# A four-layer transformer kernel: new instruction orders on all engines, fourteen zero products in place of 264

## The edit

All four order lists are replaced. In `PE_TEXT` no `Z` entry is left except a first `Z606`, so with the 8 of `IDLE_FIRST` 14 zero products remain, all at the head. At the head, too, ScalarE casts one weight chunk, not two, before the first hidden states; VectorE does the first two steps of the silu (its sigmoid) right after the first normalisation; and GpSimd sets the constant columns of the value tiles before it subtracts the first weight chunk. Every piece of the computation remains. The lists are shown here by their first lines; the rest is reordered in the same way.

```diff
-EARLY_CHUNKS = 2
+EARLY_CHUNKS = 1
...
 PE_TEXT = """
-Z616 qa000 ka001 ka012 xa003 ya004 qa105 ka100 ya011 xa102 ka113 qa015 Sa0042 ya101 ya110 qa113 va012 va115 xa113
-Sa2002 va001 xa013 Ta004 Ta100 Ta202 Z605 Ta303 va104 Sa4002 Wa003 Wa101 Ra003 Ta400 Sa0142 Ra101 Z601 Ta505 Oa00
...
-Z606 Rh005 fi011 Oh00 fi114 Z704 Hi0002 Z701 Oi01 Oi11 Oi21 fi005 Oi31 fi101 Z606 Oi00 Hj0140 Oi10 Z203 Oi20 Oi30
-qj012 kj015 vj011 Z707 Hj0004 Z710 kj002 vj005 qj001 Z603 Sj2104 Sj4021 Z610 Tj215 Tj313 Sj0004 Tj402 Z602 Wj115
...
+Z606
+qa000 ka001 ka012 xa003 ya004 qa105 ya010 ka101 xa102 ka113 qa015 Sa0041 ya100 ya112 qa113 va011 Sa2045 xa113
+va111 xa014 va000 Ta003 Ta102 Ta204 va100 Ta305 Sa4032 Wa004 Ra000 Ta404 Wa103 Sa0151 Oa00 Ra100
...
+Wh105 Rh003 fi015 Oh00 fi111 Hi0002 Oi01 Oi11 Oi21 fi003 Oi31 fi105 Oi00 Hj0110 Oi10 Oi20 Oi30
+kj012 vj013 qj015 Hj0001 kj002 qj005 vj003 Sj2101 Sj4025 Tj214 Tj313 Sj0001 Tj404 Tj505
...
 DVE_TEXT = """
-qa00 ka00 ka01 ya00 xa00 qa10 Ya00 ya01 xa10 Ya01 ka10 ka11 Ma10 qa01 ya10 ya11 qa11 Ya11 va01 Ya10 xa11 Ma00 Ma20
+qa00 ka00 ka01 xa00 ya00 qa10 Ya00 ya01 ka10 Ya01 xa10 ka11 Ma10 Ma00 qa01 ya11 qa11 ya10 Ma20 va01 Ya10 xa11 Ya11
...
@@ vector
-            def silu():
+            def sigmoid():
                 dve.wait_ge(silu_exp, 1)
                 nc.vector.tensor_scalar(cond[:, 1], cond[:, 1], 1.0, None, ALU.add).then_inc(silu_step, 1)
                 dve.wait_ge(silu_step, 1)
                 nc.vector.reciprocal(cond[:, 1], cond[:, 1]).then_inc(silu_step, 1)
+            def silu():
                 dve.wait_ge(silu_step, 2)
                 nc.vector.tensor_tensor(cond[:, 1], cond[:, 1], cond[:, 0], ALU.mult).then_inc(silu_step, 1)
...
             for tok in range(TT):
                 normalise(STAGES[0], tok)
+            sigmoid()
             dve.wait_ge(cond_in, 16)
@@ gpsimd
             nc.gpsimd.memset(zeros[:], 0.0).then_inc(zeros_set, 1)
-            low_weights(WEIGHT_CHUNKS[0])
             for big, one in ((True, 64), (False, 16)):
                 nc.gpsimd.memset(values[big][:, HI, :, :, one:one + 2], 1.0)
...
+            low_weights(WEIGHT_CHUNKS[0])
             nc.gpsimd.memset(keys_c[:], 0.0).then_inc(buffers_set, 1)
```

More of the change, by code:

```diff
@@ L100 @@
 PE_TEXT = """
-Z616 qa000 ka001 ka012 xa003 ya004 qa105 ka100 ya011 xa102 ka113 qa015 Sa0042 ya101 ya110 qa113 va012 va115 xa113
-Sa2002 va001 xa013 Ta004 Ta100 Ta202 Z605 Ta303 va104 Sa4002 Wa003 Wa101 Ra003 Ta400 Sa0142 Ra101 Z601 Ta505 Oa00
-Sa6030 Oa10 Ta011 Nb004 Ta112 Z701 Wa205 Ta603 Sa2140 Ta701 Sa4153 Ra202 Z704 Wa010 Ta214 Wa301 Ta313 Oa20 Ta410
-Ta512 Ra015 Ra301 Z717 Wa212 Sa6101 Oa01 Ra215 Oa30 Wa114 Z202 Ta612 Ta713 Ra111 Kb100 Kb004 Wa315 Hb0021 Vb103
-zb004 Oa11 Ra310 zb105 Oa21 qb003 Oa31 qb101 Z602 xb002 Vb000 xb104 Hb0153 Z607 Sb001 Sb102 qb010 qb114 Tb003 xb015
@@ L106 @@
[L106 to L120, removed]
@@ L121 @@
-Z606 Rh005 fi011 Oh00 fi114 Z704 Hi0002 Z701 Oi01 Oi11 Oi21 fi005 Oi31 fi101 Z606 Oi00 Hj0140 Oi10 Z203 Oi20 Oi30
-qj012 kj015 vj011 Z707 Hj0004 Z710 kj002 vj005 qj001 Z603 Sj2104 Sj4021 Z610 Tj215 Tj313 Sj0004 Tj402 Z602 Wj115
-Tj503 Sj4110 Tj002 Tj105 Z601 Sj6043 Wj202 Tj411 Tj510 Sj2023 Wj005 Tj601 Tj704 Sj6152 Wj210 Tj201 Tj303 Wj304
-Sj0120 Tj611 Wj105 Tj713 Tj012 Rj004 Tj115 Z605 Oj00 Wj010 Wj311 Z703 Rj012 Hk0045 Z703 Oj01 qk003 Z604 Sk2001
-Sk0024 Hk0153 Z603 Tk200 Z602 qk013 Wk205 Tk300 Z601 Sk0115 Tk003 Tk102 Z602 Wk304 Sk2103 Tk011 Wk004 Wk102 Tk115
@@ L126 @@
-Rk004 Tk212 Wk010 Wk111 Ok00 Tk315 Z704 Wk214 Z705 Wk313 Hl0001 Rk012 Z604 Ok01 fl005 fl104 Hl0132 Z610 Ol00 fl010
-Ol10 fl111 Ol20 Ol01 Ol30 Ol11 Ol21 Ol31
+Z606
+qa000 ka001 ka012 xa003 ya004 qa105 ya010 ka101 xa102 ka113 qa015 Sa0041 ya100 ya112 qa113 va011 Sa2045 xa113
+va111 xa014 va000 Ta003 Ta102 Ta204 va100 Ta305 Sa4032 Wa004 Ra000 Ta404 Wa103 Sa0151 Oa00 Ra100
+Ta503 Sa6024 Oa10 Ta010 Ta115 Nb001 Wa203 Sa2115 Ra202 Ta603 Wa010 Ta704 Oa20 Ta212 Sa4110 Ta315 Ra014
+Sa6102 Wa301 Kb103 Ta415 Ta514 Ra301 Oa01 Wa110 Ta614 Oa30 Ta712 Wa211 Ra110 Kb005 Ra211 Vb104 Wa312 Oa11 Hb0050
@@ new lines @@
+zb103 Ra312 Oa21 zb001 Oa31 qb004 qb102 Vb000 xb005 Hb0131 xb104 Sb002 Sb105 qb010 qb114 Sb301
+Tb003 xb012 Tb105 Sb200 Tb304 xb111 Wb102 Wb005 Sb013 Tb201 Rb100 Sb112 Rb005 Wb304 Sb211 Wb202 Rb304 Tb010
+Tb113 Rb202 Ob00 Tb215 Sb314 Wb111 Ob10 Wb013 Wb210 Ob20 Rb015 Ob30 Rb112 Rb213 Tb314 Ob01 Wb310 Hc0015
+Ob11 Ob21 Rb314 fc003 Ob31 fc102 Ke100 Ke001 Ve005 Oc00 Hc0143 Oc10 Oc20 Ve102 Oc30 fc011 fc113 Hd0045 Oc01
+Oc11 Oc21 kd102 Oc31 vd101 qd103 kd004 Hd0150 vd002 qd001 kd014 qd010 vd015 Sd0032 Sd2014 kd110 qd115 Td003
@@ new lines @@
+vd111 Td100 Td205 Sd4023 Wd001 Td300 Sd6045 Rd001 Td402 Wd100 Td501 Od00 Rd103 Sd0104 Td602 Td705
+Wd201 Od10 Sd4135 Td014 Td110 Rd201 Wd302 Ch005 Sd2121 Rd300 Td413 Td514 Od20 Od30 Sd6105 Wd014 Td212
+Td311 Wd213 Vh005 Rd014 Td610 Td713 Rd212 Wd111 Od01 Wd314 Rd110 Kh003 He0012 Rd314 Od11 Od21 Od31 qe100 qe004
+He0112 Se200 Se004 qe011 Te202 Te000 qe114 Se011 Se112 We000 Se314 Te011 Se210 Re002 We011 Te112
+Se104 Re011 Oe00 We200 Te312 We111 Te214 Te100 Re111 Oe01 Se302 We214 We100 We311 Oe11 Re214 Re312 Te301 Re100 Oe21
@@ new lines @@
+Re204 Oe31 We302 Oe10 Oe20 Re301 Hf0104 Oe30 gf115 uf112 Hf0010 uf014 gf015 gf000 uf001 gf102 uf105
+Of01 Of11 Of21 Of00 Of31 Of10 Of20 Of30 Hg0104 Hg0021 kg015 qg010 vg014 kg001 vg002 qg005 Sg0101
+Sg4124 Tg013 Tg115 Sg2110 Tg412 Tg513 Sg6145 Wg010 Tg212 Tg311 Sg2003 Wg214 Tg611 Tg715 Sg0040 Wg112 Tg201
+Tg303 Wg315 Tg004 Sg6025 Rg013 Wg101 Tg100 Sg4042 Og01 Tg601 Tg703 Wg005 Tg404 Tg500 Hh0152 Wg201
+Wg304 qh010 Rg003 Sh0125 Sh2114 Og00 Th010 Th113 Th212 Hh0015 Th314 Wh113 Wh212 Wh314 qh001
+Wh015 Rh010 Sh2042 Sh0035 Oh01 Th201 Th300 Kk004 Th002 Vk003 Wh201 Wh300 Th105 Wh001 Hi0120
@@ new lines @@
+Wh105 Rh003 fi015 Oh00 fi111 Hi0002 Oi01 Oi11 Oi21 fi003 Oi31 fi105 Oi00 Hj0110 Oi10 Oi20 Oi30
+kj012 vj013 qj015 Hj0001 kj002 qj005 vj003 Sj2101 Sj4025 Tj214 Tj313 Sj0001 Tj404 Tj505
+Sj4123 Wj110 Tj004 Tj101 Sj2002 Wj205 Tj411 Tj513 Sj6052 Wj004 Tj201 Tj300 Sj6145 Wj213 Tj601 Tj702 Sj0135
+Wj100 Tj612 Tj714 Wj301 Tj013 Rj000 Tj111 Oj00 Wj015 Wj312 Rj013 Hk0001 Oj01 qk004 Sk2052 Sk0030
+Hk0114 Tk205 qk011 Wk204 Tk305 Tk002 Sk0143 Wk301 Tk105 Wk000 Sk2121 Tk014 Wk100 Tk115
+Rk003 Tk210 Wk012 Wk114 Ok00 Tk315 Wk213 Wk312 Hl0041 Rk010 Ok01 fl005 fl103 Hl0120 Ol00
@@ L128 @@
+fl011 Ol10 fl114 Ol20 Ol01 Ol30 Ol11 Ol21 Ol31
 """
 ACT_TEXT = """
[L131 to L148, removed]
+c6 xa00 ya00 c7 ya01 c8 xa10 Ea10 Ea00 c10 ya11 c11 va01 ya10 Ea20 c12 xa11 va11 c13 va00 Ta00 Ea30 Ta10 Ta20 xa01
@@ new lines @@
+va10 c14 Ta30 Ea40 c15 Ra00 Ta40 Ea50 c16 Ra10 Ea01 Ea11 Ta50 Ta01 Ta11 Ea60 c17 Ea70 Ra20 Ea21 Ta70 Ea31 Ta21 Nb00
+Ta60 Ta31 Ea51 Ea41 c18 Ra01 c19 Ea61 Ta41 Ta51 Ra30 Ea71 c20 Ta61 c21 Ta71 Ra11 Ra21 Vb10 Aa00 c25 Ra31 Hb00 zb10
+c26 zb00 c27 Vb00 Aa01 xb00 Hb01 xb10 Eb00 Eb10 c28 Tb00 Eb30 Tb10 xb01 Tb30 Eb20 xb11 c29 Tb20 Rb10 Eb11 Eb01 Rb00
+Rb30 Eb21 Tb11 Tb01 Rb20 Tb21 c30 Eb31 tgelu c31 Rb01 c32 Tb31 c33 Rb21 Rb11 Ab00 c34 Hc00 c35 Rb31 c36 fc00 fc10
+Ab01 c37 Ke00 Hc01 Ve00 c38 Ve10 c39 fc01 fc11 texp Hd00 Ke10 Ac00 c40 c41 c42 kd10 c43 vd10 c44 kd00 Hd01 c45 qd10
@@ new lines @@
+vd00 qd00 kd01 c46 qd01 vd01 Ac01 Ed00 kd11 Ed20 qd11 Ed10 Td00 vd11 Td10 Td20 Ed30 c50 Td30 Ed40 Rd00 Ed50 Td40
+Ed60 Ed70 Rd10 Td50 c51 Td70 c52 Ed11 Ed01 Td60 c53 Td11 Rd20 Ed51 Td01 Ed41 c54 Rd30 Ch00 Td51 Ed21 Ed31 Td41 Td21
+Ed71 Ed61 Td31 Rd01 Td61 Td71 Rd21 Rd11 Ad00 Rd31 He00 qe10 Ad01 qe00 He01 Ee20 Ee00 qe01 Te20 Te00 qe11 Ee01 Ee11
+Te01 Re00 Ee31 Ee21 Te11 Re01 Ee10 Te31 Te21 Te10 Re11 Ee30 tgelu Re21 Re31 Te30 Re10 Re20 Vh00 Ae01 Re30 Hf01 gf11
+Hf00 Ae00 uf11 gf01 gf00 uf01 c55 gf10 texp uf00 c56 uf10 c57 c58 Af01 Hg01 Af00 Hg00 kg01 qg01 vg01 kg00 vg00 c62
@@ new lines @@
+Kh00 qg00 Eg11 Eg01 Eg41 Tg01 Tg11 Eg51 Tg41 Eg31 Eg21 Tg51 Eg61 Tg31 Tg21 Eg71 Eg20 Tg61 Tg71 Eg30 Eg00 Tg30 Tg20
+Tg00 Eg10 Rg01 Eg60 Tg10 Eg70 Eg40 Tg60 Tg70 Eg50 Tg40 Tg50 Ag01 Hh01 qh01 Rg00 Eh01 Eh21 Eh11 Eh31 Th11 Th21 Th31
+Hh00 Th01 c63 c64 qh00 c65 Ag00 Rh01 Eh20 Eh30 Eh00 Th20 Th30 Eh10 ttanh Th00 Ah01 Th10 Vk00 Hi01 Rh00 fi01 fi11
+Hi00 Ah00 fi00 c66 fi10 texp Hj01 c67 Ai01 c68 kj01 c69 qj01 vj01 Ai00 Hj00 kj00 qj00 vj00 Kk00 Ej21 Ej31 Tj21 Ej50
+Ej40 Tj31 Ej00 Tj40 Tj50 Ej10 Ej41 Tj10 Tj00 Ej51 Ej30 Tj41 Ej20 Tj51 Ej60 Tj20 Tj30 Ej70 Ej71 Tj70 Ej61 Tj60 Ej01
@@ L149 @@
+Tj61 Ej11 Tj01 Rj00 Tj11 Tj71 Rj01 Aj00 Hk00 qk00 Aj01 Ek20 Hk01 Tk20 Ek30 Ek00 qk01 Tk30 Tk00 Ek10 Ek01 Tk10 Ek11
+Tk01 Ek21 Tk11 Rk00 Tk21 Ek31 tgelu Tk31 Ak00 Rk01 Hl00 fl00 Hl01 Ak01 fl10 fl01 fl11
 """
 DVE_TEXT = """
-qa00 ka00 ka01 ya00 xa00 qa10 Ya00 ya01 xa10 Ya01 ka10 ka11 Ma10 qa01 ya10 ya11 qa11 Ya11 va01 Ya10 xa11 Ma00 Ma20
-Ma30 m0.1 xa01 Ta00 Ta10 Ta20 Ta30 va00 Ma40 Ma50 Da00 va10 Da10 x1 va11 Ra00 Ma01 Ta40 Ra10 Ma11 x2 Ma60 Ta50 Ma70
-Nb00 Ta01 Da20 Ta60 Ta11 Ma31 Ma21 Ma51 Ta70 Ma41 Da01 Ra20 Da30 silu Ta51 Ta41 Ra30 Ra01 Ta21 Da21 Ma71 Ta31 Ma61
@@ L155 @@
[L155 to L164, removed]
@@ L165 @@
```

(31 more changed lines are left out.)

8 lines of the change are left out of this document (4 added, 4 removed).

## The program it belongs to

```python
for layer in range(4):
    h = modulate(layernorm(x), cond)                       # gain and shift from cond @ W
    q, k, v = h @ Wq, h @ Wk, h @ Wv
    x = x + softmax(q @ k.T * dh ** -0.5) @ v @ Wo          # self, 16 heads
    h = modulate(layernorm(x), cond)
    q, k, v = h @ Wq, ctx @ Wk, ctx @ Wv
    x = x + softmax(q @ k.T * dh ** -0.5) @ v @ Wo          # cross, 77 context rows
    h = modulate(layernorm(x), cond)
    x = x + act(h @ W1) @ W2                               # feed-forward; layer 1 is gated
```

## Where the time went without the edit

| | |
|---|---|
| median of 3 runs | 423.73 us (419.43 to 426.32) |
| profiled execution, its own time | 418.84 us |
| profiled execution, span of the slowest core | 416.8 us (cores: 412.8 to 416.8) |
| TensorE matmul busy | 368.1 us, 88% |
| of it, the 264 zero products | 70.3 us |
| VectorE, ScalarE, GpSimd busy | 322.7, 293.8, 170.7 us |
| chain that ended last, by engine | PE 34%, DVE 28%, POOL 14%, ACT 10%, issue 9%, DMA 4% |
| granted TensorE clock, mean of the cores | 0.992 to 1.000 |

### Its profile

How to read it: one execution, slowest core, us unless ns; L and a number is a source line. 1 busy time by engine, 2 the same in 40 slices (tenths; PEclk the granted TensorE clock), 3 DMA queues, 4 the chain that set the end, 5 groups by cost and what they waited for, 6 DMA issues and landing times.

```text
span 416.8 us, 11541 instructions; the slowest of 8 cores (412.8 to 416.8 us)
## 1 busy us (share of the span) xinstructions
PE 368.1 (88%) x4358; PEld 265.4 (64%) x4358; DVE 322.7 (77%) x758; ACT 293.8 (70%) x729; POOL 170.7 (41%) x116
## 2 busy tenths in 40 slices
...
GB/s 165 285 249 104 143 259 56 153 103 50 130 231 217 184 150 173 181 185 102 2 1 2 3 36 213 126 35 2 2 103 2 2 2 1 2 4 0 2 3 25
DMA packets 11781, 38.42 MB, mean 92 GB/s; under 512 B 1303, under 2 KB 2768, under 8 KB 11728
## 3 DMA queue, kind: packets, MB, share of 16 engines
...
## 4 chain that ended last, share of the span: by engine, by line
PE 34%; DVE 28%; POOL 14%; ACT 10%; issue 9%; DMA 4%; SPq 0%; DVEq 0%; POOLq 0%; ACTq 0%
PE bank L584 8%; POOL ff_w L1541 7%; PE bank L586 7%; PE bank L585 7%; DVE turned L1158 5%; DVE neg_max L1350 5%; PE bank L664 3%; PE bank L817 3%; POOL cross_w L1541 3%; ACT probs L1065 2%; POOL self_w L1541 2%; DVE heads L1373 2%; DMA ident<-in_ident 2%; DVE mod_raw L1393 2%; POOL staging L1551 2%
## 5 line engine op out<-in xcount | busy, mean ns | idle before, releaser
L1065 ACT ACTIVATE probs<-bank,neg_max 128x256 f32<-128x256 f32 (+1 forms) x256 | 82.8, 408 | 26.4 <-DVE neg_max L1350 23.4
L1563 POOL TENSOR_TENSOR rstd<-var_eps,minus_half 128x1 f32<-128x1 f32 x24 | 13.1, 549 | 146.9 <-DVE var_eps L1170 145.3
L664 PE MATMUL bank<-zeros 128*128 128x512 f16 x264 | 70.3, 389 | 0.0
L1158 DVE TENSOR_TENSOR turned<-bank,turned 128x512 f16<-128x512 f32 (+1 forms) x96 | 63.3, 681 | 7.1 <-ACT turned L1076 6.5
L817 PE MATMUL bank<-ident,probs 128*128 128x128 f32 (+1 forms) x384 | 56.6, 279 | 5.1 <-ACT probs L1065 3.8
L1076 ACT CAST turned<-bank 128x512 f16<-128x512 f32 (+1 forms) x96 | 54.2, 599 | 9.2 <-PE bank L817 8.6
L1350 DVE TENSOR_REDUCE neg_max<-bank 128x2 f32<-128x512 f32 (+1 forms) x96 | 56.4, 611 | 5.1 <-PE bank L803 1.8
L817 PEld LDWEIGHTS bank<-ident,probs 128*128 128x128 f32 (+1 forms) x384 | 41.8, 143 | 16.1 <-ACT probs L1065 9.4
L1541 POOL TENSOR_TENSOR self_w<-staging,self_w 128x1024 f16<-128x1024 f32 x18 | 38.5, 2136 | 31.1 <-ACT self_w L933 30.4
L1541 POOL TENSOR_TENSOR cross_w<-staging,cross_w 128x1024 f16<-128x1024 f32 (+1 forms) x21 | 43.7, 2083 | 17.2 <-ACT cross_w L933 16.2
L1541 POOL TENSOR_TENSOR ff_w<-staging,ff_w 128x1024 f16<-128x1024 f32 x18 | 38.5, 2141 | 22.0 <-ACT ff_w L933 20.4
(11 more groups left out here) (203 smaller groups left out, 1116.1 us busy)
## 6 DMA issues: line engine op xcount, KB each, us to landing
...
```

Of the source, the lines that this page charges most:

```text
L664: nc.tensor.matmul(banks[b][:], zeros[:, 0:P], zeros[:], start=True, stop=True)
L1065: last = nc.scalar.activation(probs[:, n % PROBS, r * w:(r + 1) * w], bank(name, k)[:, r * w:(r + 1) * w], ACT.Exp, bias=neg_max[:, n % 4, ...
L1158: return nc.vector.tensor_tensor(o, src, high, ALU.subtract)
L1563: nc.gpsimd.tensor_tensor(rstd[:, tok:tok + 1], var_eps[:, tok:tok + 1], minus_half[:, 0:1], ALU.pow).then_inc(rstd_made, 1)
```

## A guess before measuring

No engine bounds the kernel alone; the chain passes between TensorE, VectorE and GpSimd. Sum: 423.7 - 1 (head) - 5 (zeros elsewhere) - 6 (new orders) + 4 (clock falls), about 416 us, range 404 to 430.

## Measured

Slower: a run takes 5.4% more time than it did.

| | before | changed |
|---|---|---|
| median | 421.84 us (419.43 to 426.32, 4 runs) | 444.28 us (440.06 to 445.87, 4 runs) |
| ratio, 95% interval | | 1.0536 (1.0416 to 1.0657): slower |
| profiled execution, own time | 418.84 us | 445.43 us |
| span of the slowest core (all cores) | 416.8 us (412.8 to 416.8) | 443.4 us (433.5 to 443.4) |
| granted TensorE clock, mean of the cores | 0.992 to 1.000 | 0.790 to 0.858 |

A forecast was written before the change was run, and what follows sets the result against it.

The forecast's parts named there:

- What bounds the kernel: Whole kernel: no engine alone; the chain passes between TensorE, VectorE and GpSimd, and zero products hold 3%, some 12 us.
- falls of the clock: Mainly small-head layers: without zeros, some falls to the lower clock level behind the longest gaps, costing 4 us.
- The rival that was given 0.20: Small-head layers, 250 us to end: clock stays low through most, some 20 us lost, near 436 us; chance of slower 0.20.
- The zeros outside the head: Outside the head: zeros on the chain, about 5 us, go and that time is won.
- The head: Kernel start: ten fewer zeros give back about 1 us; the rest waits for the transfers and the modulation.
- The new orders: The chain's waits between engines: they shrink by about a sixtieth, an estimated gain of 6 us.

## Review

### Why the prediction was wrong

**Main cause.** The kernel became 22.4 us slower (444.28 against 421.84 us) because the zero products were what kept TensorE's clock at 2.4 GHz in the attention stages of the small heads. With the old orders and head kept and only the zeros taken away, all but fourteen, the kernel took 447.54 us, 6.3% (interval 5.7 to 7.0%) over the kernel before, which took 420.57 us beside it; with the new orders and the zeros of layers 2 and 3 put back the two small self-attentions took 44.2 and 42.6 us, where the kernel before takes 44.5 and 42.3 and the changed one 52.8 and 49.5.

**What bounds the kernel: right for before, and changed by the change.** The prediction had no engine alone bound the kernel. On core 2 TensorE held 36% of the chain before and holds 55% after. In the self-attention of layer 2, from 268 to 292 us, the chain is TensorE alone, where VectorE's splits and maxima held 48% of it before: at 1.2 GHz eight transposes and six scores take 1.97 + 1.46 us, before 1.04 + 0.82.

**The step that failed first: falls of the clock, put at 4 us.** The mechanism was named, idle stretches where trains of zeros had stood, but the term was mis-sized: on one core the four attention stages of layers 2 and 3 lost 22.8 us (19.6 to 23.3 over the eight cores), and from 255 to 400 us the granted clock of a stretch was 0.61 to 0.71. With the old orders and no zeros but fourteen, where nothing else differs, these stages lost 21.6 to 25.9 us. The prediction took the falls for short ones behind the longest gaps. They are long: by the trace's records of the clock it stayed at 0.50 for 27.3 us on end in both self-attentions, on all eight cores, and for most of that time TensorE was busy 4.00 us of every 4 on the core looked at. The rival that was given 0.20, a low clock through the small heads, had the right stages and almost the right loss for one: it put a stretch of 50 us at 9 us too long, and the self-attentions lost 8.3 and 7.2. Its sum is wrong all the same: half of the 167 us at 9 us in 50 is 15 us, not the 20 that took it to 436 us. The four attention stages took 134.3 us before, which at its rate is 24 us, close to what they lost.

**Why the fall lasts: shown in part.** With one train of 16 zeros in the middle of each self-attention, added to the changed kernel, the clock rose within the train, so that the fall lasted 10.2 and 13.7 us in place of 27.3 on all eight cores, and stayed at 1.00 to the end of the scores. With 39 zeros at the start of each and none later, the four cores without a stretch at 0.81 kept 1.00 in six of their eight small self-attentions to within 5 us of the end; in the midst of the other two it fell, and came back after 10.2 us without a zero there. So these scores (32 rows), transposes and weighings mostly keep an upper clock that they find, and a low one comes back among them late, after 10.2 us in two cases and 27.3 us in the changed kernel; what decides between the two is open. The Trainium skill (TensorE: Matmul & The Clock Gate, Part 1, "The HAM clock gate") says that a busy engine is let up to 2.4 GHz and an idle one falls to 1.2. By that rule the clock should have come back soon after 268 us, where TensorE takes up its work behind the second wait in the changed kernel's self-attention of layer 2; the trace disagrees, with 0.50 in six slices of 4 us that are busy throughout by the profile.

**The zeros outside the head, put at 5 us to be won: wrong in sign.** That they lay on the chain did not mean that the time comes back without them. With the old orders and the zeros of layers 0 and 1 left out (and ten fewer at the head) the kernel took 424.55 us, 0.92% more than before (interval 0.69 to 1.15%); one core had four falls of the clock of 3.4 us each there and lost 5.1 us in these layers, another had one and lost 0.4. The zeros of layers 2 and 3 are priced by the main cause above. The removal of a filler has to be priced with what the clock does without it.

**The head, put at 1 us: right in size.** The first projection starts 1.1 us earlier in the mean of the eight cores, from 2.8 us earlier to 2.1 later. With the old orders and head and the same fourteen zeros it starts 1.3 us earlier, so the ten fewer zeros are enough for it, as predicted; what of it reaches the end is not shown.

**The new orders, put at 6 us: too high as far as it shows.** With the same fourteen zeros the new orders and head took 444.28 us and the old ones 447.54, 3.3 us apart, which the noise could make (1.0536 and 1.0634 times the kernel before, with intervals that overlap). With zeros kept in layers 2 and 3 only, in both, layers 0 and 1 end 2.8 us earlier with the new orders and head in the mean of the eight cores, from 7.1 us earlier to 1.9 later. In layers 2 and 3 the new orders with zeros put back took 168.7 us on one core and the old ones 163.4; the zeros were put into other banks there and the clock still fell for short times in the cross-attentions, so whether those orders are worse is open.
